# Strassen's seven products in the quantised FFN, and attention values transposed by DMA: an eight-core kernel on Trainium2

## The chip, the cores and the metric

The program runs on all 8 cores of one Trainium2 chip. Each core works on its own 2,048 of 16,384 tokens; the cores exchange nothing. The metric is the device time of the slowest core in microseconds (us), the median of several executions. A profiled execution gives the records of every engine on every core; the slowest core is the one shown.

## What is computed

```python
xn = _layernorm(x, axis=-1)
x = x + attention(xn, wq, wk, wv, wo) + ffn(xn, weight)

# attention: q, k, v = xn @ w.T, 16 heads of 128
scores  = einsum('bshd,bstd->bsht', q, k) / sqrt(128)   # heads against heads, token by token
weights = softmax(scores)
attn    = einsum('bsht,bstd->bshd', weights, v).reshape(b, s, 2048) @ wo.T

# ffn
w_scale = maximum(mean(abs(weight)), 1e-6)
w_quant = clip(round(weight / w_scale), -1, 1)
a_scale = max(abs(xn), axis=-1)
x_quant = clip(round(xn * (127 / a_scale)), -127, 127)
y = (x_quant @ w_quant.T) * (w_scale * a_scale / 127)
```

The attention is between the 16 heads of one token, never between tokens. Rotating q and k of the same token by the same angle changes no score, so the rotation is left out by the kernel. Quantised tokens are whole numbers up to 127, quantised weights are -1, 0 or 1.

## The kernel before, in words

A core's 2,048 tokens are two halves of 1,024, kept with channels on the 128 partitions: one half is 16 channel blocks x 1,024 tokens. Ten stages follow each other (L33): (half, projection) in the order (0,SQ) (0,SK) (0,SV) (1,SQ) (1,SK) (1,SV) (0,SO) (0,SF) (1,SO) (1,SF); SO is the output projection, SF the FFN. Every stage is 32 groups: 16 output blocks `ob` times two token tiles `t` of 512. A group (`project`, L410) is 16 matmuls 128x128 by 128x512 into one of four PSUM banks `mm`. 320 groups are 5,120 matmuls. A unit, the 128x2048 weights of one output block, serves two groups; there are five weight buffers `W`. GpSimd loads them (L870, cast from float32 on the way), SyncE (SP) those of the FFN (`f_load`, L312), which were quantised earlier and lie in DRAM as `wfq`.

Attention runs beside two of the stages (L35): half 0 beside (1,SQ), half 1 beside (0,SO). It is cut into 32 batches of 32 tokens; each group of such a stage is a step s. TensorE's step: `scores(s+2)`, `turn(s)` (four transposes of the normalised weights, L474, and four of the values, L477, into one bank), `mix(s-1)`, `project`. VectorE's: the maximum of the scores (L632), copy of the transposed 1,024 columns (L648), a piece of other work, reciprocal of the sums for batch s+2 (L641), eviction. ScalarE does the exponents (L817), GpSimd normalises batch s+2 (`norm`, L889). In (0,SO) the other work is `quantise_tile(s-1)` (L650: multiply L660, round L663, clip L665), then `o_out(s-1)` (L685), which adds the projection to the residual; GpSimd's program has `norm(s+2)` first and then `centre_residual(s)` (L903), which subtracts the mean from residual tile s, loaded by SP (`xr_load`, L317, after `mix(s-2)`). For half 0 there is one buffer for the centred tile, so centring waits for the quantising of the tile before (L898).

SP's program is one queue written out by hand (L336 to L395), in which each transfer may wait: what stands behind a waiting one waits too. Lists give the group at which a piece of other work is done: `XN_AT` normalises half 1's tokens in (0,SK) and (0,SV), `SUM_AT` sums the absolute FFN weights in 32 pieces of 128x1024 (from (0,SV) to (1,SQ)), after them `WS_AT` forms the mean by one matmul (L520), and `QUANT_AT` quantises the 32 pieces (L605, L608) up to (1,SV) and stores them.

In an FFN stage VectorE scales each group out of PSUM (`ffn_out`, L677), GpSimd adds it to the residual (`add_y`, L909), SP stores the tile (`out_store`) and, in half 0, loads residuals of half 1 (L390). After (0,SO) SP loads rows BA and BB for half 1 (L382); row S, the output scale, is loaded in (1,SQ) (L368) for half 0 and after (0,SF) for half 1.

## Time and profile before

| | us |
|---|---|
| median of 3 runs (lowest to highest) | 1209.02 (1208.91 to 1209.68) |
| the profiled execution | 1210.91 |
| its span, slowest of 8 cores | 1209.4 |
| spans of the eight cores | 1205.8 to 1209.4 |
| TensorE busy in the span | 1180.7 |
| VectorE, ScalarE, GpSimd busy | 561.3, 286.5, 350.0 |

All time is counted in the span of core 6, from its first to its last instruction. A row of the trace names the line of the kernel, the engine, the operation, output<-inputs, and in square brackets how long the engine had been idle before and who released it. "PE" is TensorE, "DVE" VectorE, "ACT" ScalarE, "POOL" GpSimd. Matmuls overlap in the pipeline, so the time of a run of them is read from one start to the next.

### The profile page before, as it was taken

To read this page: it belongs to the slowest core of one execution; us is meant where nothing else is said; L and a number is where in the kernel's file an instruction comes from. 1 tells how busy PE (TensorE), PEld (TensorE's weight loads), DVE (VectorE), ACT (ScalarE), POOL (GpSimd) and SP (SyncE) were. 2 spreads that over 40 slices of the span, in tenths; PEclk is the share of its full clock that TensorE was granted. 3 is DMA by queue.
4 is the path that set the end of the run, shared out by engine and by line. 5 is a ranking of instruction groups with operands and counts; after the bars stand their busy time and mean duration, and the time that the engine had idled before them with its cause. 6 is when DMAs were issued, how large, how long until landed. Compare 5 with 4: busy or idle time off the path is not lost.

```text
span 1209.4 us, 18598 instructions; the slowest of 8 cores (1205.8 to 1209.4 us)
## 1 busy us (share of the span) xinstructions
PE 1180.7 (98%) x6300; PEld 569.3 (47%) x6300; DVE 561.3 (46%) x857; ACT 286.5 (24%) x810; POOL 350.0 (29%) x358
## 2 busy tenths in 40 slices
PE   4899999999999999999999999999999999999998
PEld 2444444444445555544444445555544444444443
DVE  5468512222436665743433306878722248773221
ACT  5655300000005666500000005555300000000000
POOL 0010012322323232211111104555433354432333
PEclk9999999999999999999999999999999999999999
DMA  9499556567986887799899764555366695443442
GB/s 256 115 210 246 115 103 128 115 120 157 178 198 155 189 182 153 182 208 193 197 181 205 152 132 93 126 110 137 112 176 226 210 222 86 84 124 128 158 149 79
DMA packets 64123, 190.15 MB, mean 157 GB/s; under 512 B 7584, under 2 KB 7712, under 8 KB 61984
## 3 DMA queue, kind: packets, MB, share of 16 engines
q0 software_dynamic: 18432, 67.12, 34.9%
q1 hardware_dynamic: 45600, 121.85, 32.7%
q8 instruction: 53, 0.87, 0.3%
q14 instruction: 38, 0.31, 0.1%
HBM read 230.85 MB, written 25.20 MB: 212 GB/s over the span
## 4 chain that ended last, share of the span: by engine, by line
PE 95%; DMA 3%; SPq 0%; DVE 0%; issue 0%; POOLq 0%; DVEq 0%
PE mm L433 91%; DMA KV<-x 3%; PE av L487 1%; PE tr L474 1%; PE tr L477 1%; PE sc L458 1%; DMA W<-wq 1%; SPq L269 0%; DVE KV L624 0%; POOLq L937 0%; PE sc L405 0%; DVE G L677 0%; PE sc L452 0%; SPq L338 0%; SPq L337 0%
## 5 line engine op out<-in xcount | busy, mean ns | idle before, releaser
L433 PE MATMUL mm<-R,W 128*128 128x512 bf16 x5120 | 1119.0, 379 | 3.2 <-DMA W<-wq 2.8
L433 PEld LDWEIGHTS mm<-R,W 128*128 128x128 bf16 x5120 | 498.1, 98 | 591.6 <-issue 6.3
L624 DVE CAST KV<-mm 128x512 bf16<-128x512 f32 x64 | 44.3, 692 | 256.9 <-PE mm L433 256.9
L797 ACT ACTIVATE KV<-mm 128x512 bf16<-128x512 f32 x64 | 38.2, 597 | 384.3 <-PE mm L433 384.3
L677 DVE SCALAR_TENSOR_TENSOR G<-mm,wsc,S 128x512 f32<-128x512 f32 x64 | 48.0, 751 | 171.1 <-PE mm L433 171.1
L817 ACT ACTIVATE G<-sc,nmax 128x128 bf16<-128x128 f32 x256 | 90.7, 366 | 110.2 <-DVE nmax L632 100.5
L889 POOL TENSOR_TENSOR G<-G,rsum 128x512 bf16<-128x512 bf16 x64 | 66.3, 1037 | 154.0 <-DVE rsum L641 154.0
L909 POOL TENSOR_TENSOR KV<-KV,G 128x512 f32<-128x512 f32 x60 | 76.0, 1267 | 119.9 <-DVE G L677 119.6
L903 POOL TENSOR_TENSOR G<-KV,BA 128x512 f32<-128x512 f32 x60 | 75.6, 1268 | 25.7 <-DMA KV<-xr 17.8
L875 POOL DMA_DIRECT2D W<-wv x32 | 24.4, 762 | 171.7 <-PE mm L433 167.9
L660 DVE TENSOR_TENSOR G<-G,BB 128x512 f32<-128x512 f32 x64 | 58.7, 918 | 25.1 <-POOL G L903 24.4
L875 POOL DMA_DIRECT2D W<-wk x32 | 22.0, 688 | 165.3 <-PE mm L433 165.1
L632 DVE TENSOR_REDUCE nmax<-sc 128x4 f32<-128x512 f32 x64 | 44.1, 689 | 33.2 <-PE sc L458 33.0
L875 POOL DMA_DIRECT2D W<-wq x32 | 18.0, 564 | 131.7 <-PE mm L433 93.9
L817 ACT ACTIVATION_READ_ACCUMULATOR G<-sc,nmax 128x1 f32 x256 | 52.0, 203 | 0.0
L575 DVE TENSOR_TENSOR R<-G,BB 128x512 bf16<-128x512 f32 x32 | 25.5, 805 | 46.6 <-POOL G L882 46.6
L648 DVE COPY G<-tr 128x1024 bf16<-128x1024 bf16 x64 | 43.6, 682 | 1.2 <-PE tr L477 1.1
L529 DVE BATCH_NORM_STATS2 stats<-KV 128x6 f32<-128x512 f32 x64 | 39.9, 679 | 8.5 <-DMA KV<-x 8.4
L826 ACT ACTIVATE R<-av 128x512 bf16<-128x512 f32 x64 | 38.9, 608 | 12.9 <-PE av L487 12.8
L882 POOL TENSOR_TENSOR G<-G,BA 128x512 f32<-128x512 f32 x32 | 40.6, 1275 | 0.6
L685 DVE TENSOR_TENSOR KV<-mm,KV 128x512 f32<-128x512 f32 x60 | 40.4, 674 | 0.2 <-issue 0.2
L875 POOL DMA_DIRECT2D W<-wo x32 | 18.6, 581 | 72.4 <-PE mm L433 65.3
(65 smaller groups left out, 582.4 us busy)
## 6 DMA issues: line engine op xcount, KB each, us to landing
G<-wf SPq DMA_DIRECT2D x37, 512.0 KB, 6.9
KV<-x SPq DMA_DIRECT2D x16, 1024.0 KB, 11.6
W<-wq POOLq DMA_DIRECT2D x32, 512.0 KB, 7.6
W<-wk POOLq DMA_DIRECT2D x32, 512.0 KB, 6.8
W<-wv POOLq DMA_DIRECT2D x32, 512.0 KB, 7.1
W<-wo POOLq DMA_DIRECT2D x32, 512.0 KB, 5.2
W<-wfq SPq DMA_DIRECT2D x32, 512.0 KB, 3.7
KV<-xr SPq DMA_DIRECT2D x60, 256.0 KB, 3.3
```

Source lines behind the costliest of these rows:

```text
L433: m = e.matmul(mm[n % 4][:], W[u % NW][:, c * 128:(c + 1) * 128], mov, start=(c == 0), stop=(c == KC - 1))
L624: e.tensor_copy(qk_out(h, stg_, ob, t), bank_view(n, stg_)).then_inc(v_ev, 1)
L632: e.tensor_reduce(nmax[:, n % 4, :], sc[b % 2][:].rearrange("p (j c) -> p j c", c=128), axis=AX.X, op=ALU.max, negate=True).then_inc(v_mx, 1)
L648: e.tensor_copy(ATV[b % 2], tr[:]).then_inc(v_tr, 1)
L660: e.tensor_tensor(buf, buf, BB[:, t * 512:(t + 1) * 512], ALU.mult).then_inc(v_dq, 1)
L677: e.scalar_tensor_tensor(tb[s % 2], mm[n % 4][:], wsc[:, 0:1], S[:, (s % 2) * 512:(s % 2 + 1) * 512], ALU.mult, ALU.mult).then_inc(v_ev, 1)
L817: m = e.activation(Abuf[b % 3][:, j * 128:(j + 1) * 128], sc[b % 2][:, j * 128:(j + 1) * 128], AF.Exp, bias=nmax[:, n % 4, j:j + 1], accum ...
L875: e.dma_start(out=W[u % NW][:], in_=w_in[stg_][u % NOB]).then_inc(d_w[u % NW], 16)
L882: e.tensor_tensor(xt[i % 2], xt[i % 2], BA[:, i // 16 * 512:i // 16 * 512 + 512], ALU.add).then_inc(g_xn, 1)
L889: e.tensor_tensor(A, A, rsum[:, n % 4, :].unsqueeze(2).to_broadcast([128, 4, 128]), ALU.mult).then_inc(g_norm, 1)
L903: e.tensor_tensor(tb[s % 2 if h else 0], y_tile(s), BA[:, (s % 2) * 512:(s % 2 + 1) * 512], ALU.add).then_inc(g_d, 1)
L909: e.tensor_tensor(y_tile(s), y_tile(s), tb[s % 2], ALU.add).then_inc(g_y, 1)
```

## The change

1. **FFN by seven products.** The 1,024 x 2,048 quantised tokens and the 2,048 x 2,048 quantised weights are cut in two along tokens, channels and outputs. Instead of eight products of quarters, seven are formed (Winograd's form of Strassen's scheme) from sums and differences of quarters. A stage SF is now 56 products `(b, m)`, m from 1 to 7, b one of eight output blocks of a quarter, each 8 matmuls of 128x128 by 128x512. All values stay whole numbers that bfloat16 holds. Products 4 and 7 are accumulated in PSUM on top of product 2, and 3 and 6 on top of 5, between evictions; the sum M2 + M5 - M1 is kept in SBUF (`fbuf`) by a copy on ScalarE (`keep_m2`) and two VectorE adds, and products 7 and 6 add it.
2. **Token sums beside the first products.** VectorE forms the fourth, first and sixth operand in 12 instructions of 128x1024 bf16, GpSimd the third and seventh in 16 of 128x512, at the start of either FFN stage. The order `SEQ` puts products 2, 5, 4, 3 of three blocks first.
3. **Weight factors.** GpSimd forms five sums or differences for each quad of quantised pieces; SP stores seven factors of 256 KB for each quad. The sums of absolute weights move to (0,SK) and (0,SV), their matmul to the end of (0,SV), quantising to (1,SQ) to (1,SV) at each 2.75th group.
4. **Values of the second attention by DMA.** In (0,SO) TensorE no longer transposes the values; SP issues `dma_start_transpose` of 128x512 for each batch into one of two buffers `VT`, behind the residual load of the same step. VectorE copies 512 columns in place of 1,024. The first two transfers wait for the last evictions of (1,SV) and stand in front of the first residual load.
5. **Two buffers for the centred tile** in half 0 (`tq`), so centring waits for the tile two before.
6. Twelve residual tiles of half 1 are loaded in (0,SF) in place of 24, the others in (1,SO). Row S is loaded at the start of (0,SF).

The core of the diff:

```diff
+SEQ = [(b, m) for m in (2, 5, 4, 3) for b in range(3)]
+SEQ += [(0, 1), (1, 1), (0, 6), (1, 6), (0, 7), (1, 7), (2, 1), (2, 6), (2, 7)]
+SEQ += [(b, m) for b in range(3, 8) for m in (2, 5, 1, 4, 3, 7, 6)]
...
-SUM_AT = [INDEX[0, SV, 6 + p, 0] for p in range(10)]
-SUM_AT += [first(1, SQ) + s for s in range(22)]
-WS_AT = first(1, SQ) + 23
-QUANT_AT = [first(1, SQ) + 26 + k for k in range(6)]
-QUANT_AT += [first(1, SK) + 2 * k for k in range(26)]
+SUM_AT = [first(0, SK) + 8 + (5 * p) // 3 for p in range(32)]
+WS_AT = first(0, SK) + 62
+QUANT_AT = [first(1, SQ) + 1 + (11 * k) // 4 for k in range(32)]
...
+        def turn_values(h, b):
+            n = h * NBATCH + b
+            if b == 0:
+                for g in range(4):
+                    k = INDEX[h, SV, NOB - 1, 1] - g
+                    e.wait_ge(evictor(k), EVICTED[k])
...
+            if h == 1 and b < 2:
+                e.wait_ge(p_av, NBATCH)
+            elif n >= 2:
+                e.wait_ge(p_av, n - 1)
+            e.dma_start_transpose(VT[b % 2].rearrange("p (g d) -> p g d", d=128),
+                                  KV3[:, b, 1, :]).then_inc(d_vt[b % 2], 16)
...
         load_row(BB, QFACTOR, 0, d_BB)
+        turn_values(1, 0)
+        turn_values(1, 1)
         for h in range(2):
             for s in range(NBATCH):
-                if h == 0 or s >= NBATCH - AHEAD:
+                if h == 0 or s >= 12:
                     xr_load(h, s)
+                if h == 0 and s >= 2:
+                    turn_values(1, s)
...
+        def product(h, q):
+            b, m = SEQ[q]
+            u = unit(h, SF, q)
+            i = h * 8 + b
+            bank = M1_BANKS[b % 2] if m == 1 else BANKS[b % 3][m in (5, 3, 6)]
...
+            if m == 4:
+                e.wait_ge(a_c2, i + 1)
+            elif m == 3:
+                e.wait_ge(v_e, i + 1)
+            elif m == 7:
+                e.wait_ge(v_y[0], i + 1)
+            elif m == 6:
+                e.wait_ge(v_y[1], i + 1)
+            for c in range(8):
+                if b == 0:
+                    key, of, each, more = {
+                        2: (v_xq, NBATCH, 2, 1), 5: (v_xq, NBATCH, 2, 18), 4: (v_x4, 8, 1, 1),
+                        3: (g_x3, 8, 1, 1), 1: (v_x1, 8, 1, 1), 6: (v_x6, 8, 1, 1),
+                        7: (g_x7, 8, 1, 1)}[m]
+                    e.wait_ge(key, h * of + each * c + more)
...
+                at = (q % 2) * 1024 + c * 128
+                r = e.matmul(bank, W[u % NW][:, at:at + 128], mov,
+                             start=(c == 0 and m in (1, 2, 5)), stop=(c == 7),
+                             skip_group_check=True)
...
-            for j in range(4):
-                m = e.transpose(tr[:, 512 + j * 128:512 + (j + 1) * 128],
-                                KV3[:, b, 1, j * 128:(j + 1) * 128], ident[:])
+            if h == 0:
+                for j in range(4):
+                    m = e.transpose(tr[:, 512 + j * 128:512 + (j + 1) * 128],
+                                    KV3[:, b, 1, j * 128:(j + 1) * 128], ident[:])
...
+            if m == 5:
+                e.wait_ge(a_c2, i + 1)
+                e.tensor_tensor(fb, B, fb, ALU.add).then_inc(v_e, 1)
+                return
+            if m == 1:
+                e.wait_ge(v_e, i + 1)
+                e.tensor_tensor(fb, M1_BANKS[b % 2], fb, ALU.subtract).then_inc(v_f, 1)
+                return
...
+            if y >= 2:
+                e.wait_ge(g_y, y - 1)
+            to = tb[y % 2]
+            if m in (4, 3):
+                e.scalar_tensor_tensor(to, A if m == 4 else B, wsc[:, 0:1], row,
+                                       ALU.mult, ALU.mult).then_inc(v_y[k], 1)
+                return
+            e.wait_ge(v_f, i + 1)
+            e.tensor_tensor(to, A if m == 7 else B, fb, ALU.add).then_inc(v_y[k], 1)
+            e.wait_ge(v_y[k], i + 1)
+            e.scalar_tensor_tensor(to, to, wsc[:, 0:1], row, ALU.mult, ALU.mult
+                                   ).then_inc(v_g, 1)
...
-                ffn_out(h, 2 * ob + t)
+                if ob == 0:
+                    for k in range(4):
+                        sum_tokens(h, 4, k)
+                ffn_out(h, ob)
+                if 3 <= ob < 7:
+                    sum_tokens(h, 1, ob - 3)
+                if 8 <= ob < 12:
+                    sum_tokens(h, 6, ob - 8)
...
-            if h == 0 and s >= 1:
-                e.wait_ge(v_xq, s)
+            elif h == 0:
+                e.wait_ge(v_xq, s - 1)
...
+                if ob == 0:
+                    for c in range(8):
+                        sum_tokens_3(h, c)
+                if SEQ[ob][1] in Y_AT:
+                    add_y(h, ob)
+                if 6 <= ob < 12:
+                    sum_tokens_7(h, ob - 6)
+                elif ob == 12:
+                    sum_tokens_7(h, 6)
+                    sum_tokens_7(h, 7)
```

## Rows read from the trace of the kernel before

**Rows 1.** The page: TensorE's busy time, and the chain that ended last, by engine.
```profile
PE 1180.7 (98%) x6300; PEld 569.3 (47%) x6300; DVE 561.3 (46%) x857; ACT 286.5 (24%) x810; POOL 350.0 (29%) x358
...
PE 95%; DMA 3%; SPq 0%; DVE 0%; issue 0%; POOLq 0%; DVEq 0%
```

**Rows 2.** Waits of TensorE: who waited <- for whom: us in total, times, longest.
```profile
PE mm L433 <- DMA W<-wq: 2.8, 2, 2.0
...
PE av L487 <- DVE wsc L596: 0.4, 1, 0.4
```

**Rows 3.** Windows of (0,SK), (1,SK), (0,SO), (0,SF): busy us by engine, clock, DMA share, GB/s.
```profile
123.00:233.00 110.00, 110.00 (x511) 49.83 (x510) 29.55 (x45) 17.06 (x27) 21.18 (x26) 1.00 0.59 114
...
514.00:623.00 109.00, 109.00 (x507) 49.42 (x506) 42.09 (x48) 9.56 (x16) 14.51 (x15) 1.00 0.91 196
...
734.00:873.00 139.00, 138.50 (x1013) 78.11 (x1014) 108.70 (x218) 74.44 (x299) 77.72 (x75) 1.00 0.50 118
873.00:983.00 110.00, 110.00 (x513) 49.83 (x511) 25.42 (x35) 0.60 (x1) 41.75 (x36) 1.00 0.72 204
```

**Rows 4.** The chain of waits in (1,SQ): start, us; two successive steps' projections.
```profile
451.54 3.45 PE mm L433 x16
...
455.88 3.45 PE mm L433 x16
```

**Rows 5.** Groups by line and shape (mean ns), and one line alone (min/median/max ns).
```profile
L909 POOL TENSOR_TENSOR KV<-KV,G 128x512 f32<-128x512 f32 x60 | 76.0, 1267 | 119.9 <-DVE G L677 119.6 <-issue 0.2
...
L677 DVE SCALAR_TENSOR_TENSOR G<-mm,wsc,S 128x512 f32<-128x512 f32 x64 | 48.0, 751 | 171.1 <-PE mm L433 171.1
...
L648 DVE COPY G<-tr 128x1024 bf16<-128x1024 bf16 x64 | 43.6, 682 | 1.2 <-PE tr L477 1.1
...
L685 DVE TENSOR_TENSOR KV<-mm,KV 128x512 f32<-128x512 f32 x60 | 40.4, 674 | 0.2 <-issue 0.2
...
L660 DVE TENSOR_TENSOR G<-G,BB x64: 681/693/1671, 740.2 to 1092.9; 128x512 f32<-128x512 f32 x64
```

**Rows 6.** Timeline (start, us) of (0,SO): its beginning, second and last norm, FFN's start.
```profile
733.29 0.39 PE L458 MATMUL sc<-KV,R 128*128 128x128 bf16 x4
...
734.50 0.38 PE L474 MATMUL tr<-ident_s,G 128*128 128x128 bf16 x4 [0.83 <-DVE KV L624]
...
742.15 1.04 POOL L889 TENSOR_TENSOR G<-G,rsum 128x512 bf16<-128x512 bf16 x1 [2.76 <-DVE rsum L641]
...
864.38 1.04 POOL L889 TENSOR_TENSOR G<-G,rsum 128x512 bf16<-128x512 bf16 x1 [2.09 <-DVE rsum L641]
...
872.92 2.32 PE L433 MATMUL mm<-R,W 128*128 128x512 bf16 x10
```

**Rows 7.** Timeline of one step in the middle of (0,SO), GpSimd and VectorE.
```profile
803.23 1.04 POOL L889 TENSOR_TENSOR G<-G,rsum 128x512 bf16<-128x512 bf16 x1 [2.09 <-DVE rsum L641]
...
804.23 1.27 POOL L903 TENSOR_TENSOR G<-KV,BA 128x512 f32<-128x512 f32 x1
...
805.60 0.69 DVE L660 TENSOR_TENSOR G<-G,BB 128x512 f32<-128x512 f32 x1
...
806.40 0.43 DVE L663 TENSOR_SCALAR G<-G 128x512 f32<-128x512 f32 x1
...
806.93 0.43 DVE L665 TENSOR_SCALAR R<-G 128x512 bf16<-128x512 f32 x1
...
807.27 0.17 DVE L641 RECIPROCAL rsum<-sums 128x4 f32<-128x4 f32 x1
...
807.60 1.03 POOL L889 TENSOR_TENSOR G<-G,rsum 128x512 bf16<-128x512 bf16 x1 [1.57 <-DVE rsum L641]
```

**Rows 8.** DMA: residual loads (us to landing), and line 282's broadcast rows, min/median/max.
```profile
KV<-xr SPq DMA_DIRECT2D x60, 256.0 KB, 3.3
...
DMA to landing us min/median/max: 6.6/8.7/13.8
```

**Rows 9.** Timeline: the last scaling of the kernel.
```profile
1204.78 0.75 DVE L677 SCALAR_TENSOR_TENSOR G<-mm,wsc,S 128x512 f32<-128x512 f32 x1 [2.70 <-PE mm L433]
```

More of the change, by code:

```diff
@@ L42 @@
         GROUPS += [(0, SQ, ob, t) for ob in range(NW, NOB) for t in range(2)]
+    elif _st == SF:
+        GROUPS += [(_h, SF, q, 0) for q in range(NPROD)]
     else:
@@ L211, in build_nc @@
     v_ev = sem("v_ev")
+    a_c2 = sem("a_c2")
+    v_e = sem("v_e")
+    v_f = sem("v_f")
+    v_y = [sem(f"v_y{i}") for i in range(4)]
+    v_g = sem("v_g")
+    v_x1 = sem("v_x1")
+    v_x6 = sem("v_x6")
+    v_t = sem("v_t")
+    g_q = sem("g_q")
+    v_x4 = sem("v_x4")
+    g_x3 = sem("g_x3")
+    g_x7 = sem("g_x7")
     v_mx = sem("v_mx")
@@ new lines, in quad_stores, with finish_quad @@
+        def quad_stores(k):
+            b = k // 4
+            e.wait_ge(v_wq, 2 * k + 2)
+            if k % 4 == 0:
+                factor_store(b, 3, quad[0], 0)
+            elif k % 4 == 1:
+                factor_store(b, 4, quad[1], 1)
+            elif k % 4 == 2:
+                e.wait_ge(g_q, 5 * b + 1)
+                factor_store(b, 1, csum, 4)
+            else:
+                e.wait_ge(g_q, 5 * b + 2)
+                factor_store(b, 7, quad[2], 2)
+        def finish_quad(b):
+            e.wait_ge(g_q, 5 * b + 3)
+            factor_store(b, 6, quad[3], 3)
+            e.wait_ge(g_q, 5 * b + 4)
+            factor_store(b, 2, quad[0], 0)
+            e.wait_ge(g_q, 5 * b + 5)
+            factor_store(b, 5, quad[1], 1)
@@ L466, in turn @@
             e.wait_ge(g_norm, n + 1)
-            if b == 0:
+            if b == 0 and h == 0:
                 for g in range(2):
@@ L511, in tensor_prog @@
                 if s >= 1:
-                    if n == WS_AT + 1:
-                        e.wait_ge(v_ws, 1)
                     mix(ah, s - 1)
-            project(n)
+            if stg_ == SF:
+                product(h, ob)
+            else:
+                project(n)
             if n == WS_AT:
                 e.wait_ge(v_wa, 33)
-                e.wait_ge(a_av, n - first(1, SQ))
+                e.wait_ge(a_xt, 8)
                 e.matmul(av[:, 0:1], ones, wacc[:, 32:33], start=True, stop=True
@@ L821, in exponent, with keep_m2 @@
             m.then_inc(a_exp, 1)
+        def keep_m2(h, q):
+            b, m = SEQ[q]
+            i = h * 8 + b
+            e.wait_ge(p_mm, INDEX[h, SF, q, 0] + 1)
+            if b < 2:
+                e.wait_ge(p_av, 2 * NBATCH)
+            elif b == 2:
+                e.wait_ge(g_d, (h + 1) * NBATCH)
+            p = earlier(h, b)
+            if p is not None:
+                e.wait_ge(v_y[2], p + 1)
+                e.wait_ge(v_y[3], p + 1)
+            e.activation(fbuf[b % 3], BANKS[b % 3][0], AF.Copy).then_inc(a_c2, 1)
         def mixed(h, b):
```

339 lines of the change are left out of this document (246 added, 93 removed).

## The prediction, made before the changed kernel ran

> **What bounds the kernel now.** I read the page first: TensorE is busy for 98% of the span, and the chain of work that ended last is 95% TensorE [rows 1]. Then the waits of TensorE: after the start-up they are a few single ones below 3 us, among them 0.4 us for the weight scale [rows 2]. So nearly every matmul taken away shortens the kernel, as long as the other engines keep pace with a TensorE that does less. That "as long as" is the question, so the windows by stage came next [rows 3]: VectorE is busy 109 of 139 us in the first output stage (0,SO), and the DMA engines are at 0.72 in (0,SF) and 0.91 in (1,SK), which move other data beside the weights. Steps are in [rows 4]: in a stage with attention one step is 455.88 - 451.54 = 4.34 to 4.35 us, 3.45 of it the 16 projection matmuls (0.2156 each); the other 0.90 are four groups of four small matmuls, 0.225 a group. Waits of each step's instructions add nothing visible to that sum.
>
> **Seven products.** Before, an FFN stage has 32 groups x 16 = 512 matmuls; after, 56 products x 8 = 448. 2 x 64 x 0.2156 = 27.6 us leave TensorE. What is new must hide: per block of seven products (12.07 us) VectorE has two adds from PSUM (0.67), two scalings from PSUM (0.75), and for the last two products an add and a scaling (1.42 each): 5.7 us. GpSimd has four adds of 1.27: 5.1 us [rows 5]. In the steady blocks product 7 needs the eviction of product 4, which ended 1.72 us before and takes 0.75 plus hops, so it is ready about 0.8 us early; 6 behind 3 is the same. No loss there. ScalarE's copy of product 2 has 3.4 us.
>
> The first 21 products are tight, since the token sums stand there. GpSimd: eight sums of 128x512 (bf16, nearest row 1.04 [rows 7]) until about 8.6 us into the stage, then from 13 us twelve adds of 1.27 interleaved with eight more sums: 12 to 29.2 us without a gap. Product (0,7) starts at 16 x 1.725 = 27.6 and wants the eighth sum 1.5 us later, at 29.1. VectorE's twelve sums of 128x1024 bf16 have no row. Lower bound 0.68, the 128x1024 bf16 copy in [rows 5]; upper bound 1.2, twice the 512-element add less its overhead. On top, the add whose two inputs both lie in SBUF goes from 0.69 to as much as 1.67 us [rows 5], in places where GpSimd is working, so a sum beside a busy GpSimd can cost about 1 us more. With 1.6 us for each under cover of GpSimd, product (0,6), which wants its last sum near 25.5 us, gets it at 25.0. I take 0.5 us of stall for each FFN stage, bounds 0 and 5: 1.0 us in all. The Trainium skill ("VectorE: DVE Perf Modes", rules for kernel authors) says that a dense bf16 tensor_tensor from SBUF to SBUF runs at twice the rate; by that rule the sums sit at the lower bound, no run here shows it yet, and the sum would lose 0.5 to 1 us of its stalls.
>
> **Second attention: one group of transposes less.** (0,SO) falls by 32 x 0.225 = 7.2 us of matmuls, to 4.12 us a step, and turn(1,0) no longer waits for the last eviction of (1,SV), 0.83 us [rows 6]. If only TensorE counted, that is 8.0 us. But there is a loop over two other engines [rows 7]: normalise the weights (GpSimd, 1.00 to the next start), centre a residual tile (GpSimd, 1.37 until VectorE starts), quantise (0.80 + 0.53 + 0.34), reciprocal for the next step (0.33), and again. Its round is 807.60 - 803.23 = 4.37 us, and 864.38 - 742.15 = 122.2 us for 28 rounds [rows 6, 7]: the loop already sets itself, and stands only just beside TensorE's 4.35. The change keeps the order in both programs. Two buffers remove a wait (centring tile s on quantising s-1) that the order implies anyway, because the reciprocal stands behind the quantising and the centring behind the normalising. The copy that shrinks from 1024 to 512 columns is outside the loop. So normalised weights come every 4.37 us for a TensorE that wants them every 4.12; what it has in hand at the start, near 4 us, is used up, and then it waits.
>
> Working: T0 = 733.29, the first scores of the stage. The loop's second norm began at T0 + 8.9, its last at T0 + 131.1, and the FFN began at 872.92 = T0 + 139.6 [rows 6]. After the change turn(31) follows its norm at once: 1.04 + 0.1 hop, turn 0.22, mix 0.22, project 3.45, mix 0.22 = 5.25 us from that norm's start to the FFN. The stage then is x + 122.2 + 5.25, x being where the second norm starts. x moves, since the residual loads now stand behind two transposing transfers in SP's queue, and those wait for the last evictions (T0 + 1.2). Three issues of 0.4 bring the first residual's issue to T0 + 2.0; landing takes 3.3 [rows 8], I add 0.7 for the transfers in front: T0 + 6.0. Centring 1.37, quantising until the norm 2.0: x = 9.4. The stage is 137.0, a gain of 2.7 us. Bounds: residuals in time, x = 8.2, gain 3.9; two slow transfers in front, x = 12, gain 0.1. The stall of mix(0) for its first turned values (issue T0 + 1.2, wanted T0 + 4.3) disappears in the same slack.
>
> What a transposing transfer costs is shown by no row. Bounds: 2 us, under the 3.3 of a residual of twice the bytes, and 13.8 us, the slowest of the broadcast rows [rows 8]; I take 3 us as it is 128 KB between SBUF and SBUF, nearest in kind to the residual. Each has about two steps, 8.2 to 8.7 us, from its issue to its use. The Trainium skill ("VectorE: DVE Perf Modes", the three transpose paths) gives 1309 ns for a 128x128 transpose by DMA and prefers TensorE where PSUM will do; four in a row are, as an estimate, 5.2 us. That changes the start of the stage and is a rival below.
>
> **The rest.** The weight-scale matmul moves to the end of (0,SV), and its 0.4 us wait goes [rows 2]: -0.4. Weight sums move into (0,SK), (0,SV): 32 loads of 512 KB in 52 groups. VectorE has room (30 of 110 us busy there), the DMA engines less: written, W 76 + tokens 43 + pieces 91 = 210 GB/s, against 196 at a share of 0.91 in (1,SK) [rows 3]. That makes 0.98. Cover: five weight buffers, 34 us, and 10 us between the last piece and the matmul that wants it; I charge 0.2, bounds 0 and 8. GpSimd makes five weight factors a quad (2 x 1.04 each), three of them at once: 6.2 us in front of the next norm in (1,SQ), which has about 1.2 us to spare, twice: 0.3, bounds 0 and 3. The FFN's weights are 512 KB each 3.45 us instead of each 6.9: with stores and residuals about 255 GB/s, a share of 0.90 at (0,SF)'s 204 per 0.72 [rows 3]. A load is issued at least 8 us ahead, and a residual of half the bytes lands in 3.3 [rows 8]: nothing, and 3 us if the queue slips. Scaling row S is loaded at FFN start + 1, lands in 6.6 to 13.8, median 8.7 [rows 8], and is wanted at 12.1: nothing. Tail: last product, add 0.67, hop, then the scaling in SBUF instead of the one step [rows 9], partly beside GpSimd's add: +1.1, bounds 0.8 and 2.
>
> **Sum.** -27.6 - 2.7 - 0.4 + 1.0 + 0.2 + 0.3 + 1.1 = -28.1 us. The profiled execution took 1210.9 (span 1209.4), the median of the runs is 1209.0; from the first comes 1182.8, from the median 1180.9. I forecast 1181.
>
> **Rivals.**
> (a) The FFN's start stalls: sums of 1.9 us each, the last at 29.9 for a product that wants it at 25.5, in both halves, +8.6 in place of +1.0: 1188.6. For it: the 1.67 us maximum. Against: bf16 at double rate in the copy. 0.14.
> (b) The first transposing transfers hold the residuals back. With 5.2 us for each of two, x becomes 1.2 + 0.4 + 10.4 + 3.3 + 1.4 + 2.0 = 18.7, and the loop never wins it back: 9.3 above my x of 9.4, 1190. 0.11.
> (c) DMA saturates in (0,SK) and (0,SV), 10% short: 17 us of delay less 10 of cover, +7: 1188. 0.08.
> (d) The loop gives way (centring ahead of the norm somewhere, or faster steps): all 8.0 us come, 1175.7. Against: 28 equal rounds. 0.07.
> (e) Slower than before. Place: mix(s) in (0,SO) waiting for its turned values. Two buffers mean that transfer s is issued after mix(s-2), so two steps cannot be shorter than landing + 0.7 us. Above 8 us of landing it costs time; 28 us are lost when a step grows by 0.94, two steps to 10.6, landing 9.9 us. With 12 us a step is 6.35, 30 x 1.98 = +59: 1240. For it: broadcasts that take up to 13.8 us. Against: four times the bytes, from DRAM. 0.05.
> The forecast keeps 0.50, between 1178 and 1185; 0.05 is for what I have not seen.
>
> **Range and chances.** 1176 to 1191 holds the forecast and (a) to (c), and most of (d); outside are (e), the unseen and edges. A measurement of this kernel can tell about 0.2% (2.4 us) from no change. Faster 0.94, same 0.01, slower 0.05.
>
> **What would show it.** FFN stages of 96.6 us plus a stall below 1 us near product (0,6) or (0,7); TensorE waiting for GpSimd's norm in front of the transposes, from about the middle of (0,SO) on, some 4 to 5 us in all, and a round there of still 4.37 us; residual centring that waits for its DMA at that stage's start; DMA share near 1 in (0,SK). Wrong would be: waits of mix for the turned values in every step, no waits in (0,SO) at all, or TensorE waiting for weights.

## The result, and the profile of the changed kernel

The median is 1215.29 us over 13 executions, against 1209.55 us for the kernel before over 13 executions on the same chip. Four of the first 13 and one of the second ran longer on a die with a lower clock; such executions are left out of every ratio in this document and of the medians of the experiments, and without them the changed kernel's median is 1211.95 us, from 1209.84 to 1215.74. The ratio is 1.0028, with a 95% interval of 1.0019 to 1.0036: the change makes the kernel slower by 0.3%, where 1181 us was forecast. The profiled execution took 1215.6 us, its span 1214.1 us; it is one of the longer ones.

The page of the changed kernel, first its busy times, then its chain of work that ended last:

```profile
span 1214.1 us, 18978 instructions; the slowest of 8 cores (1198.2 to 1214.1 us)
...
PE 1159.4 (95%) x6044; PEld 552.4 (45%) x6044; DVE 630.1 (52%) x945; ACT 296.0 (24%) x826; POOL 473.6 (39%) x430
...
PE 76%; DMA 10%; DVE 4%; POOL 4%; issue 4%; SPq 1%; ACT 1%; DVEq 0%; POOLq 0%; ACTq 0%
```

Against [rows 1], TensorE has 256 instructions fewer and is busy for 21 us less, yet the span grew by 5 us. Its part of the last chain fell from 95% to 76%; the rest is DMA, VectorE and GpSimd. Also new is the distance between the cores: 15.9 us, where it was 3.6. Core 0, at 1198.2 us, is 8.9 us faster than it was. The metric takes the slowest.

So the saving is there, and waits have eaten it. The waits of TensorE on core 7, the slowest (who waited <- for whom: us in total, times, longest):

```profile
PE av L701 <- DMA G<-KV: 11.0, 5, 4.1
PE sc L640 <- POOL R L1236: 7.1, 6, 1.7
PE mm L591 <- DVE G L954: 3.0, 1, 3.0
...
PE sc L640 <- DVE R L909: 2.3, 2, 2.0
```

In this order: `mix` waits for values that the DMA transposes; a product waits for GpSimd's seventh token sum; a projection waits for the eviction of a bank; a product waits for VectorE's sixth token sum. None of the four stands in [rows 2].

The table gives where they fall: the length of a stage, from the first projection or product matmul of the stage to that of the next, worked out from the starts of these matmuls on each core. "Forecast" is the prediction in this measure. Cores whose matmul records are incomplete are left out, here and below. (0,SO) stands together with the stage ahead of it, since the wait that went there moved the border by 1.2 us.

| us | (1,SV) + (0,SO) | (0,SF) | (1,SO) | (1,SF) | tail |
|---|---|---|---|---|---|
| before, all | 112.6 + 138.0 = 250.6 | 110.5 | 110.5 | 110.5 | 4.9 |
| forecast | 247.9 | 97.2 | 110.5 | 97.2 | 6.0 |
| after, core 0 | 111.4 + 141.6 = 253.0 | 105.4 | 110.5 | 104.2 | 6.0 |
| after, core 1 | 111.4 + 142.8 = 254.2 | 106.3 | 118.7 | 103.5 | 6.0 |
| after, core 7 | 111.4 + 147.8 = 259.2 | 106.2 | 115.4 | 102.9 | 6.0 |

On cores 3, 5 and 6 the four columns lie between 253.4 and 254.7, 105.3 and 106.2, 117.3 and 118.7, 102.5 and 103.5 us, so core 7 stands out in the first and the FFN stages are alike on all. Of the other stages (0,SK) and (1,SK) took 110.5 us and (0,SV) 113.1, as forecast; (1,SQ), which was 138.7, took 138.1 to 138.9 us, on core 7 139.8. On core 7 the four columns are 11.3, 9.0, 4.9 and 5.7 us over the forecast, 30.9 together; 1182.8 + 30.9 is 1213.7 of the 1215.6 measured. The rest is about 1 us in (1,SQ) and 0.9 in the start-up, which varies by some us between cores and executions in either kernel.

**The beginning of (0,SO)**, timeline of core 7 (start, us; in brackets the idle time before and who released it):

```profile
735.36 0.39 PE L666 MATMUL sc<-KV,R 128*128 128x128 bf16 x4
...
736.65 3.29 SPq L449 DMA_TRANSPOSE G<-KV  x2
...
740.00 1.04 SPq L468 DMA_DIRECT2D G<-xr  x2
...
743.93 0.57 PE L701 MATMUL av<-G 128*128 128x128 bf16 x4 [4.06 <-DMA G<-KV]
...
744.29 5.15 PE L591 MATMUL mm<-R,W 128*128 128x512 bf16 x16
...
745.01 1.26 POOL L1201 TENSOR_TENSOR G<-G,BA 128x512 f32<-128x512 f32 x1 [4.79 <-DMA G<-xr]
...
748.51 1.04 POOL L1182 TENSOR_TENSOR G<-G,rsum 128x512 bf16<-128x512 bf16 x1 [2.23 <-DVE rsum L860]
...
761.66 0.59 PE L701 MATMUL av<-G 128*128 128x128 bf16 x4 [3.52 <-DMA G<-KV]
...
770.17 1.04 POOL L1182 TENSOR_TENSOR G<-G,rsum 128x512 bf16<-128x512 bf16 x1 [6.32 <-DVE rsum L860]
...
872.28 1.04 POOL L1182 TENSOR_TENSOR G<-G,rsum 128x512 bf16<-128x512 bf16 x1 [2.09 <-DVE rsum L860]
...
876.64 1.04 POOL L1182 TENSOR_TENSOR G<-G,rsum 128x512 bf16<-128x512 bf16 x1 [2.09 <-DVE rsum L860]
```

The two transposing transfers hold SP's queue for 3.3 us; the residuals are issued at T0 + 4.6 (T0 = 735.36) and land at T0 + 9.65. The norm that the prediction called the second begins at T0 + 13.15. That norm stood at T0 + 8.9 before [rows 6]. The first `mix` waits 4.06 us for its transfer. The round of the loop is again 876.64 - 872.28 = 4.36 us [rows 7], so what is late stays late. On this core three of the 28 rounds are longer, by 6.0 us in all: the longest, 8.57 us up to 770.17, follows a `mix` that waited 3.52 us for its transfer. From the last norm to the FFN's first product (883.56 in the timeline of TensorE) are 6.9 us. So the stage is 13.15 + 28 x 4.36 + 6.0 + 6.9 = 148.1 us from T0. On core 0, where `mix` waited only 0.3 us, it is 13.12 + 122.05 + 6.9 = 142.1. On the other six cores that norm begins at T0 + 13.4 to T0 + 14.7.

What one such transfer costs (all on line 449; duration of its issue ns min/median/max, and its landing):

```profile
L449 SPq DMA_TRANSPOSE G<-KV x32: 1173/1174/2914, 736.7 to 876.7; - x32
...
DMA to landing us min/median/max: 2.8/5.0/10.9
```

**The start of (0,SF)**, which begins at 883.56 on core 7; timeline, first of GpSimd, then of VectorE (one row) and TensorE:

```profile
883.11 11.46 POOL L1229 TENSOR_TENSOR R<-R 128x512 bf16<-128x512 bf16 x8
...
900.13 1.58 POOL L1248 TENSOR_TENSOR KV<-KV,G 128x512 f32<-128x512 f32 x1 [5.55 <-DVE G L940]
...
902.78 1.71 POOL L1248 TENSOR_TENSOR KV<-KV,G 128x512 f32<-128x512 f32 x1
904.46 1.15 POOL L1236 TENSOR_TENSOR R<-R 128x512 bf16<-128x512 bf16 x1
905.57 1.71 POOL L1248 TENSOR_TENSOR KV<-KV,G 128x512 f32<-128x512 f32 x1
...
915.65 3.87 POOL L1236 TENSOR_TENSOR R<-R 128x512 bf16<-128x512 bf16 x3
...
904.60 0.75 DVE L940 SCALAR_TENSOR_TENSOR G<-sc,wsc,S 128x512 f32<-128x512 f32 x1 [1.23 <-POOL KV L1248]
...
911.87 0.59 PE L640 MATMUL sc<-R,W 128*128 128x512 bf16 x2 [2.03 <-DVE R L909]
...
916.94 0.38 PE L640 MATMUL sc<-R,W 128*128 128x512 bf16 x1 [1.68 <-POOL R L1236]
...
920.04 3.62 PE L640 MATMUL tr<-R,W 128*128 128x512 bf16 x8
```

GpSimd needs 905.57 - 902.78 = 2.79 us for an add and a seventh sum, one pair for each product of 1.725 us. The add takes 1.71 us here and 1.27 where VectorE is not at its sums. The eight third sums took 1.43 each. Between them and the first add GpSimd stood for 5.55 us, waiting for VectorE's first scaling, so the adds began 16.6 us into the stage. The last seventh sum ends at 919.5, which is 36.0 us into the stage; the forecast was 29.2. Product (0,7) takes from 914.02 to 920.04, 6.0 us for eight matmuls, and (0,6) had waited 2.0 just before, for VectorE's sixth sum. VectorE was held up by GpSimd there: a scaling writes into a buffer that an add of GpSimd must have read, and VectorE stood for 1.23 us before the scaling at 904.60 and before the two that follow it.

**The clock.** After these waits TensorE is slower for a while: the eight matmuls from 920.04 to the next row of that timeline at 923.45 are 0.43 us each, where one takes 0.2156 [rows 4]. Windows of core 7 by engine, with the granted clock, the DMA share and GB/s at the end of the row: ahead of the waits and right behind them:

```profile
896.00:904.00 8.00, 8.00 (x38) 3.67 (x38) 6.80 (x11) 0.00 (x0) 3.87 (x3) 1.00 0.50 192
918.00:926.00 8.00, 6.92 (x19) 2.61 (x20) 2.94 (x4) 0.00 (x0) 5.63 (x6) 0.57 0.79 205
```

A granted clock of 0.57 as a mean is a stretch that is mostly at the lower of the two levels, 1.2 GHz. From 920.04 to 929.35 the 32 matmuls took 9.3 us and not 6.9: 2.4 us that no wait shows. The same follows the wait in (0,SO) above: 16 matmuls from 744.29 last 5.15 us, in place of 3.62 in that modelled form. The first wait here, of 2.03 us up to 911.87, has no such stretch behind it: eight matmuls from 912.30 take 1.72 us.

**The start of (1,SO)**, core 1. First its timeline, then its DMA issues between 972 and 1004 us (count, KB each, median us to landing):

```profile
976.67 1.00 SPq L390 DMA_DIRECT2D BA<-rows  x1
...
981.72 13.98 PE L591 MATMUL mm<-R,W 128*128 128x512 bf16 x64
...
996.99 2.47 POOL L1201 TENSOR_TENSOR G<-G,BA 128x512 f32<-128x512 f32 x2 [11.15 <-DMA BA<-rows]
...
1001.83 4.46 PE L591 MATMUL mm<-R,W 128*128 128x512 bf16 x11 [6.13 <-DVE G L954]
```

```profile
KV<-xr SPq DMA_DIRECT2D x7, 256.0 KB, 8.8
...
BA<-rows SPq DMA_DIRECT2D x1, 512.0 KB, 20.1
```

Row BA, the means of half 1, is loaded only behind product (6,6) of (0,SF), since its first 512 columns serve as the third `fbuf` until then. It is issued at 976.67 and lands 20.1 us later, in a stretch where residuals take 8.8 us and not 3.3 [rows 8]. GpSimd's centring stands for 11.15 us, VectorE evicts late, and TensorE, after 64 matmuls into the four banks, stands for 6.13 us in front of its fifth group. On core 0, which issued the row at 971.6, it landed in 13.9 us, and the stage took 110.5 us.

### The profile page after: what moved, and what is told of

It reads as the page before. It is cut to its first block, busy times and chain, and to the rows that moved or that the text cites. A ratio compares the mean times of both kernels' runs of the same rounds, so it can differ in the third digit from the quotient of the medians.

```text
span 1214.1 us, 18978 instructions; the slowest of 8 cores (1198.2 to 1214.1 us)
## 1 busy us (share of the span) xinstructions
PE 1159.4 (95%) x6044; PEld 552.4 (45%) x6044; DVE 630.1 (52%) x945; ACT 296.0 (24%) x826; POOL 473.6 (39%) x430
## 4 chain that ended last, share of the span: by engine, by line
PE 76%; DMA 10%; DVE 4%; POOL 4%; issue 4%; SPq 1%; ACT 1%; DVEq 0%; POOLq 0%; ACTq 0%
PE mm L591 63%; PE mm L640 4%; DMA G<-KV 4%; PE sc L640 3%; DMA KV<-x 3%; PE tr L640 2%; DMA BA<-rows 1%; POOL R L1236 1%; PE av L640 1%; PE av L701 1%; POOL G L1201 1%; DMA wfq<-BB 1%; PE sc L666 1%; POOL KV L1248 1%; PE tr L682 1%
## 5 line engine op out<-in xcount | busy, mean ns | idle before, releaser
L591 PE MATMUL mm<-R,W 128*128 128x512 bf16 x4096 | 902.3, 381 | 5.9 <-DVE G L954 3.0
L591 PEld LDWEIGHTS mm<-R,W 128*128 128x128 bf16 x4096 | 398.7, 98 | 477.1 <-issue 14.5
L1248 POOL TENSOR_TENSOR KV<-KV,G 128x512 f32<-128x512 f32 x60 | 80.2, 1337 | 85.1 <-DVE G L940 55.6
L640 PE MATMUL sc<-R,W 128*128 128x512 bf16 x288 | 67.5, 380 | 9.5 <-POOL R L1236 7.1
L640 PE MATMUL mm<-R,W 128*128 128x512 bf16 x320 | 73.9, 385 | 0.0
L1168 POOL DMA_DIRECT2D W<-wk x32 | 19.5, 610 | 138.4 <-PE mm L591 138.3
L1168 POOL DMA_DIRECT2D W<-wv x32 | 21.1, 661 | 134.2 <-PE mm L591 134.2
L1201 POOL TENSOR_TENSOR G<-KV,BA 128x512 f32<-128x512 f32 x45 | 56.8, 1266 | 36.1 <-DMA KV<-xr 20.0
L882 DVE TENSOR_TENSOR G<-G,BB 128x512 f32<-128x512 f32 x48 | 51.2, 1066 | 31.8 <-POOL G L1201 31.7
L1112 ACT ACTIVATE G<-sc 128x512 f32<-128x512 f32 x6 | 3.6, 597 | 231.2 <-PE sc L640 231.2
L640 PEld LDWEIGHTS mm<-R,W 128*128 128x128 bf16 x320 | 31.9, 100 | 39.5 <-issue 3.0
L640 PEld LDWEIGHTS sc<-R,W 128*128 128x128 bf16 x288 | 28.1, 98 | 46.0 <-issue 14.0
## 6 DMA issues: line engine op xcount, KB each, us to landing
KV<-x SPq DMA_DIRECT2D x16, 1024.0 KB, 11.9
```

Source lines behind the costliest of these rows:

```text
L591: m = e.matmul(mm[n % 4][:], W[u % NW][:, c * 128:(c + 1) * 128], mov, start=(c == 0), stop=(c == KC - 1))
L640: r = e.matmul(bank, W[u % NW][:, at:at + 128], mov, start=(c == 0 and m in (1, 2, 5)), stop=(c == 7), skip_group_check=True)
L882: e.tensor_tensor(buf, buf, BB[:, t * 512:(t + 1) * 512], ALU.mult).then_inc(v_dq, 1)
L1168: e.dma_start(out=W[u % NW][:], in_=w_in[stg_][ob]).then_inc(d_w[u % NW], 16)
L1201: e.tensor_tensor(tq[h][s % 2], y_tile(s), BA[:, (s % 2) * 512:(s % 2 + 1) * 512], ALU.add).then_inc(g_d, 1)
L1248: e.tensor_tensor(y_tile(s), y_tile(s), tb[y % 2], ALU.add).then_inc(g_y, 1)
```

## The experiments

Kernels that are compared ran on one chip and share the runs of the kernel before: its median was 1211.09 us beside the first four here, and 1209.56 or 1209.57 beside those that mend several things. The changed kernel was measured apart from them, so they are set against it by their ratios.

**The values of the second attention back on TensorE**, all else as in the change.

```diff
-        turn_values(1, 0)
-        turn_values(1, 1)
...
-                if h == 0 and s >= 2:
-                    turn_values(1, s)
...
-            if h == 0:
+            if True:
                 for j in range(4):
                     m = e.transpose(tr[:, 512 + j * 128:512 + (j + 1) * 128],
```

> The changed kernel with one part undone: TensorE transposes the values of the second attention again, no transposing transfers. Theory (stages): the changed kernel loses in four separate places, (0,SO), the start of either FFN, and the start of (1,SO); this run touches the first alone. (0,SO), 141.6 to 147.8 us in the changed kernel by core and 138.0 before, comes back to 137 to 138.5 on every core, as its residuals are no longer behind transfers and the 4.37 us loop stands beside a 4.35 us step; the FFN stages keep about 106 and 103 us. Whole: 1204 to 1209. Rival (DMA load): the transfers disturb the stages behind them too; then (0,SF) and (1,SO) get shorter as well, and the whole is below 1200.

Measured: 1208.87 us, ratio 0.9981 (0.997 to 0.9992), against 1.0028 for the change. (1,SV) + (0,SO) is 112.6 + 138.0 us on every core, as before the change and 2.4 to 8.6 us under the changed kernel's three rows above. (0,SF) stays at 102.2 to 106.8, (1,SO) at 111.4 to 120.3, (1,SF) at 103.3 to 104.1. So everything that (0,SO) lost came with the transfers, and none of the other three losses goes with them.

**Row BA loaded at the start of (0,SF)**, with the third `fbuf` in free token columns.

```diff
-    fbuf = [G[:, 512:1024], G[:, 1024:1536], BA[:, 0:512]]
+    fb2 = [R[1][:, 12288:13312].bitcast(F32), R[2][:, 12288:13312].bitcast(F32)]
...
+                load_row(BA, NEGMEAN, 1, d_BA)
...
-                if h == 0 and (b, m) == (6, 6):
-                    e.wait_ge(v_y[2], 6)
-                    e.wait_ge(v_y[3], 6)
-                    load_row(BA, NEGMEAN, 1, d_BA)
```

> The changed kernel with the row of means for half 1 (BA) loaded at the start of (0,SF), as in the kernel before; the third buffer of the kept sums, which lay in BA, lies in the unused end of the token-sum tensor. Theory (stages): on most cores the first groups of (1,SO) wait since the centring of residuals waits for this row, which took 20 us to land at the crowded end of (0,SF); (1,SO), 115 to 119 us on seven cores, comes back to 110.5 on all, the other stages stay. Whole: 1204 to 1209, and less spread between cores. Rival (crowded DMA): the row was only the last of several late things (residuals, weights); then (1,SO) stays above 113.

Measured: 1210.10 us, ratio 0.9984 (0.9967 to 1.0). (1,SO) is 110.5 us on all six cores that can be read, where the change had up to 118.7. The late row is the whole cause of that stage's loss. The whole missed the 1204 to 1209 expected, and the cores are still 11.7 us apart: (0,SO) was 142.1 to 148.3 us and (0,SF) 103.6 to 109.4.

**The seventh token sum on VectorE**, in four instructions of 128x1024 in place of GpSimd's eight.

```diff
+            elif which == 7:
+                e.wait_ge(v_x4, 8 * h + 2 * k + 2)
+                e.wait_ge(v_x1, 8 * h + 2 * k + 2)
+                e.tensor_tensor(xs[:, X7, c, :], x21, xs[:, X1, c, :], ALU.add
+                                ).then_inc(v_x7, 2)
...
+                for k in {7: (0,), 12: (1, 2), 13: (3,)}.get(ob, ()):
+                    sum_tokens(h, 7, k)
...
-                if 6 <= ob < 12:
-                    sum_tokens_7(h, ob - 6)
```

> The changed kernel with the seventh operand's sums on VectorE (4 of 128x1024) in place of GpSimd (8 of 128x512 in either FFN stage). Theory (GpSimd paces the first 21 products: an add of 1.7 us and a sum of 1.15 us for each product of 1.725 us): (0,SF) falls from 105 to 106 us to below 99, (1,SF) from 103 to below 99, the waits for GpSimd's sums are gone and with them the stretches at half clock behind them. Whole: 1200 to 1204. Rival (VectorE is as late): VectorE's sums get late in turn, the waits move to its sixth and seventh operand and each FFN stage keeps over 102 us.

Measured: 1200.11 us, ratio 0.9907 (0.9892 to 0.9922). (0,SF) is 97.3 to 98.8 us, (1,SF) 96.7; the forecast was 97.2 for both. Timeline of GpSimd on core 3 at the start of (0,SF):

```profile
891.63 4.93 POOL L1248 TENSOR_TENSOR KV<-KV,G 128x512 f32<-128x512 f32 x3 [5.55 <-DVE G L945]
```

The adds begin as late in the stage as in the change, behind the same wait of 5.55 us, and are nearly as long, 1.64 us on average. They still fit into a product of 1.725 us, and a sum of 1.15 beside each does not. No product waits for a sum any more, VectorE's sixth included. So it is GpSimd's load that stalled the products, on both engines' sums. (1,SO) is 114.8 to 120.9 us here: its row is as late as before.

**The first two residuals ahead of the transposing transfers** in SP's queue.

```diff
+        xr_load(0, 0)
+        xr_load(0, 1)
         turn_values(1, 0)
         turn_values(1, 1)
...
-                if h == 0 or s >= 12:
+                if (h == 0 and s >= 2) or s >= 12:
```

> The changed kernel with the first two residual loads of (0,SO) issued in front of the first two transposing transfers. Theory (start of the loop): the loop of 4.37 us rounds starts where the first residual lands; it was 9.6 us into the stage on core 0 and is at hand now, so the second norm starts near 9 in place of 13 us, and (0,SO) is 3 to 4 us shorter on each core, 138 to 144. Whole: 1208 to 1212. Rival (transfers of values): the stage is set by the values' landing (2.8 to 10.9 us, median 5.0), and the gain is below 1 us.

Measured: 1211.92 us, ratio 1.0008 (0.999 to 1.0025). In the profiled execution (0,SO) is 136.9 to 137.1 us on five cores and 141.8 on core 1. Timeline of core 7, where the first scores begin at 730.01, first GpSimd, then one step and the last transposes:

```profile
738.34 1.04 POOL L1184 TENSOR_TENSOR G<-G,rsum 128x512 bf16<-128x512 bf16 x1 [2.23 <-DVE rsum L862]
...
860.39 1.04 POOL L1184 TENSOR_TENSOR G<-G,rsum 128x512 bf16<-128x512 bf16 x1 [2.09 <-DVE rsum L862]
...
845.59 0.61 ACT L1119 ACTIVATE R<-av 128x512 bf16<-128x512 f32 x1
...
846.00 0.39 PE L684 MATMUL tr<-ident_s,G 128*128 128x128 bf16 x4
...
846.45 0.38 PE L703 MATMUL av<-G 128*128 128x128 bf16 x4
...
863.19 0.39 PE L684 MATMUL tr<-ident_s,G 128*128 128x128 bf16 x4
```

The second norm is at T0 + 8.3, the lower bound of the prediction, and 28 equal rounds later, 122.05 us, comes the last. With 6.9 us behind it the stage is 137.3 us from T0, against a forecast of 137.0. That the place in the queue set the start of the loop is so shown. How the loop holds TensorE is another matter: the last norm ends at 861.43 and its transposes start at 863.19, so TensorE does not wait for the norm. In a step of 4.36 us it loses its time in front of `mix`, which starts 0.45 us behind the transposes in place of 0.22, just after ScalarE's copy of the product before (845.59 + 0.61). That copy stands in ScalarE's program behind the exponents, and those behind VectorE's maximum. The whole kernel gained less than the stage: the interval overlaps that of the change (1.0019 to 1.0036). In the profiled execution (1,SO) is again 111.8 to 118.9 us and (0,SF) 103.6 to 106.4, and a core's sum hangs on these too. On core 1 one round is 9.25 us (up to 766.3): a late transfer within the stage, which this edit does not touch. By its norms core 6, whose stage cannot be read, lost 5.3 us in the same way.

**Three edits together, values on TensorE** (the first, second and third kernel above in one).

> The edits of the first three experiments together: values transposed by TensorE again, row of means early, seventh sums on VectorE; what is left of the change are the seven products and the moved weight work. Theory (four separate places): stages (0,SO) 138.0, (0,SF) 96.7 to 97.5, (1,SO) 110.5, (1,SF) 96.7 us, granted clock at least 0.998. 27.6 us of products less 1.1 us of tail: 26 to 27 us below the kernel before in the same job. Rival (another limit behind them, such as DMA share in the FFN): over 5 us of waits remain, a gain below 21 us.

Measured: 1183.14 us (1182.55 to 1184.63), ratio 0.9783 (0.9768 to 0.9798): 2.2% faster than the kernel before. The span, and the waits of TensorE on its slowest core:

```profile
span 1182.1 us, 19109 instructions; the slowest of 8 cores (1178.0 to 1182.1 us)
```

```profile
PE tr L677 <- DVE KV L836: 1.5, 2, 0.8
PE av L635 <- DMA W<-wfq: 1.3, 2, 0.7
```

Behind the start-up no wait is longer than 0.8 us, and the cores are 4.1 us apart. The stages are 138.0, 96.7 (98.4 on core 4), 110.5 and 96.7 us. This is what the seven products are worth: -27.6 of matmuls, +1.1 of tail and -0.4 for the weight scale are -26.9, and -26.4 us were measured.

**Three edits together, values by DMA** (residuals first, row BA early, seventh sum on VectorE).

> Values by DMA, with the first two residuals in front, row of means early, seventh sums on VectorE. Theory (the loop of 4.37 us a round sets (0,SO)): (0,SO) near 137 us, 1 us below e5_mended_values_on_tensor in spite of 7 us less on TensorE; TensorE waits in its second half for the normalised weights or what hangs on them; whole 27 to 28 us below the kernel before. Rival (the loop does not bind, values' transfers do): (0,SO) away from 137, either way, with waits of mix for its transfers.

Measured: 1184.51 us, ratio 0.9793 (0.9777 to 0.9809), 25.1 us below the kernel before, where 27 to 28 were expected. (0,SO) is 136.9 to 137.3 us on five cores and 140.3 on core 7. The transfers bring about 2.3 us in the two stages together (248.3 against 250.6), and core 7, where seven came late, gives back 3.4. Nothing is left that the measurement can tell from values on TensorE.

**One buffer for the centred tile**, the kernel above otherwise.

```diff
-    tq = [[tb[0], S[:, 0:512]], tb]
+    tq = [[tb[0], tb[0]], tb]
...
-                e.wait_ge(v_xq, s - 1)
+                e.wait_ge(v_xq, s)
```

> As e8_mended with the second buffer for tiles to quantise taken away again (half 0 centres into one buffer and waits for the quantising of the tile before). Theory (the order of the programs implies that wait): no difference to e8_mended, within 1 us, in (0,SO) and in the whole. Rival (the buffer helps): (0,SO) grows by more than 2 us.

Measured: 1187.67 us, from 1182.31 to 1191.56, ratio 0.9796 (0.977 to 0.9822); the profiled execution is the longest of these three, so the whole does not settle whether one buffer costs anything. I had expected no difference beyond 1 us. On cores 4, 5 and 7 (0,SO) is 137.0, 137.0 and 136.9 us, exactly as with two buffers: the second one does nothing there. On cores 1, 2 and 3 it is 150.5, 143.4 and 145.9, and `mix` waits 11.9, 8.6 and 9.6 us for transfers that landed in up to 12.3 us. Whether one buffer makes such lateness worse this run cannot say; the changed kernel, with two, had an 11.0 of the same kind on core 7.

**Four buffers for the turned values**, issued two steps earlier.

```diff
-                e.wait_ge(p_av, n - 1)
-            e.dma_start_transpose(VT[b % 2].rearrange("p (g d) -> p g d", d=128),
+                e.wait_ge(p_av, n - 3)
+            e.dma_start_transpose(VT[b % 4].rearrange("p (g d) -> p g d", d=128),
...
-                if h == 0 and s >= 2:
-                    turn_values(1, s)
+                if h == 0 and 2 <= s < NBATCH - 2:
+                    turn_values(1, s + 2)
```

> As e8_mended, with four buffers for transposed values in place of two, so each transfer is issued four steps before its use. Theory (a transfer that takes up to 11 us has only two steps of 4.1 to 4.4 us): no wait of TensorE for a transfer beyond the first two, (0,SO) at 137 us on every core, spread between cores smaller than in e8_mended and e9_mended_one_buffer (137 to 150); the 4.37 us loop still sets the stage, so it does not fall below 136. Rival (the transfers are slow since they queue behind residuals and each other): with more in flight they land later still, and waits stay.

Measured: 1183.27 us (1182.0 to 1185.87), ratio 0.979 (0.9774 to 0.9807). `mix` waits once on each core, 0.7 to 2.0 us for one of the first transfers, and never later in the stage; with two, core 7 of the kernel of three edits with values by DMA waited seven times, 7.1 us in all. (0,SO) is 136.8 to 137.4 us, on core 4 139.5, where one round is longer by 2.4 us. Timeline of core 4, TensorE, VectorE, GpSimd:

```profile
740.66 0.38 PE L707 MATMUL av<-G 128*128 128x128 bf16 x4 [2.03 <-DMA G<-KV]
...
740.89 5.30 PE L597 MATMUL mm<-R,W 128*128 128x512 bf16 x16
...
746.59 0.69 DVE L857 TENSOR_REDUCE nmax<-sc 128x4 f32<-128x512 f32 x1 [3.47 <-PE sc L672]
...
749.50 1.04 POOL L1195 TENSOR_TENSOR G<-G,rsum 128x512 bf16<-128x512 bf16 x1 [4.55 <-DMA KV<-xr]
```

`mix` had waited 2.03 us for its transfer, the 16 matmuls behind it took 5.1 us in place of 3.45 (granted clock 0.66 from 741 to 746), so the next scores came late, VectorE's maximum stood for 3.47 us, and the norm followed. The last row names a residual that landed at 749.40, but a norm waits only for VectorE's reciprocal, which starts at 749.19, 0.31 us ahead of the norm, as in the steps before (0.31 and 0.33). So two more steps of lead cover every landing within the stage in this execution, and not those of its start, where the issue itself waits for the last evictions of (1,SV). It is no faster than values on TensorE.

**Centring ahead of the norm**, to break the loop of 4.37 us: with transfers, and with values on TensorE.

```diff
+            if stg_ == SO and h == 0 and ob + t > 0:
+                centre_residual(h, 2 * ob + t)
...
-            if stg_ == SO:
+            if stg_ == SO and (h == 1 or ob + t == 0):
```

> As e8_mended, with one edit more: in (0,SO) GpSimd centres residual s before it normalises batch s+2, so that the two buffers are used and the chain from quantising over the norm to centring is cut. Theory (loop): (0,SO) falls from 137 to 131 to 133 us, a step is 4.12 us, unless values land later than two steps; whole 32 to 34 us below the kernel before. Rival (transfers): their landing, median 5.0 us with a maximum of 10.9 for 8.2 us of room, takes it back, (0,SO) stays over 135.

> As e5_mended_values_on_tensor (values transposed by TensorE), with GpSimd centring residual s ahead of normalising batch s+2. In e7_mended_centre_first this order made VectorE's multiply run beside GpSimd's centring, 1.5 to 2.2 us in place of 0.7, and the stage 137 to 141 us where 131 to 133 was expected. Theory (VectorE takes 4.4 us a step that way whoever transposes): (0,SO) 139 to 142 us against 138.0 in e5, whole 1 to 4 us above e5. Rival (the transfers of values alone kept e7 from its 131 us): (0,SO) stays at 138.0, TensorE never waits.

Measured with transfers: 1185.67 us, ratio 0.9798 (0.9783 to 0.9813), (0,SO) 137.3 to 141.0 us, where 131 to 133 was expected: not one of the 7 us that TensorE could save. Timeline of two steps of core 7, GpSimd and VectorE:

```profile
804.98 0.66 DVE L960 TENSOR_TENSOR KV<-mm,KV 128x512 f32<-128x512 f32 x1
...
809.09 0.66 DVE L960 TENSOR_TENSOR KV<-mm,KV 128x512 f32<-128x512 f32 x1
...
810.59 2.15 DVE L883 TENSOR_TENSOR S<-S,BB 128x512 f32<-128x512 f32 x1
810.91 1.27 POOL L1209 TENSOR_TENSOR G<-KV,BA 128x512 f32<-128x512 f32 x1
...
813.82 0.66 DVE L960 TENSOR_TENSOR KV<-mm,KV 128x512 f32<-128x512 f32 x1
```

The multiply of the quantising now runs beside GpSimd's centring and takes 2.15 us in place of 0.69 [rows 7], in every second step 1.53; from one eviction to the next are 4.11 and 4.73 us, 4.42 on average. The loop over two engines is gone, and VectorE alone, busy for 38.1 of 40 us from 770 to 810, is as slow.

Measured with values on TensorE: 1183.19 us, ratio 0.9789 (0.9774 to 0.9803), (0,SO) 138.3 to 138.6 us. My theory had expected 139 to 142, the rival 138.0; neither came. The multiply in (0,SO), on core 3 (min/median/max ns), first in this kernel:

```profile
L872 DVE TENSOR_TENSOR G<-G,BB x16: 680/1266/1274, 738.0 to 868.1; 128x512 f32<-128x512 f32 x16
```

and in the same kernel with the norm first:

```profile
L872 DVE TENSOR_TENSOR G<-G,BB x16: 681/692/848, 735.3 to 865.7; 128x512 f32<-128x512 f32 x16
```

It is longer by 0.57 us without any transfer, so the lengthening comes with GpSimd's work. Only 0.3 to 0.6 us reach the stage, as a step of TensorE has 4.35 us here. How much of the up to 4 us in the kernel with transfers comes from the longer multiply and how much from the transfers stays open.

## Why the prediction was wrong, by its own steps

**What held.** The 27.6 us are there ((1,SF) is 96.7 us in all seven kernels above with the seventh sum moved), as are the loop's round of 4.37 us (4.36 measured), the gain of the wait in `turn(1,0)`, the +1.1 us of tail (4.9 to 6.0), the bf16 sums at 0.67 where GpSimd is at rest, and no harm from the weight sums: (0,SK) is 110.5 us, and rival (c) did not come. That the loop sets (0,SO) from the moment the first residual lands held too, and with residuals first the stage is what I forecast, within 0.4 us. That agreement is in part luck, as two errors cancel in it: the norm is earlier, 8.3 in place of 9.4, and from the last norm to the FFN are 6.9 us and not 5.25, because a projection is still under way when that norm is done. The wait I named as the sign, TensorE in front of the transposes for 4 to 5 us in all, did not come: the loop reaches TensorE through VectorE's maximum and ScalarE's copy, in front of `mix`. (What I called Winograd's form above is Strassen's own: in the code each operand is a sum or difference of two quarters, five of tokens and five of weights.)

**"Three issues of 0.4", "I add 0.7 for the transfers in front".** These are the sizes that failed in (0,SO). An issue is 1.17 us at the least, two were 2.6 to 3.9, and landing took 4.8 to 6.6 us for a residual behind them, not 4.0: x = 13.1 in place of 9.4 on cores 0 and 7, 3.7 us, and up to 14.7 on the others. I took the price of an issue from ordinary loads. Rival (b) names this mechanism, with x = 18.7.

**"I take 3 us" for a transposing transfer.** The median was 5.0 us on core 7, 4.5 on core 0, the maximum 10.9. The Trainium skill ("VectorE: DVE Perf Modes", the three transpose paths) gives 1309 ns for 128x128, by which four are 5.2 us as an estimate; the trace agrees in the median. But the median was never the danger: two buffers cover 8 us, and the tail lies above that on some cores. Rival (e) has the mechanism, and its "above 8 us of landing" fits the rows (10.9 on core 7, 6.6 on core 0, which hardly waited); it came in five waits on one core, which lengthened its rounds by 6.0 us, and not in each step; the other cores waited one to three times, 0.3 to 5.0 us in all.

**"0.5 us of stall for each FFN stage".** This step failed most: 9.0 and 5.7 us on core 7. I bounded the sums of VectorE from both sides, up to 1.6 us under cover of GpSimd, and left those of GpSimd at 1.04 and its adds at 1.27, the lengths they had beside an idle VectorE. The third sums took 1.43, the seventh 1.15 to 1.65 and the adds 1.58 to 1.76. A budget that I had summed to end at 29.2, 0.1 us behind its need, ended at 36.0. Of these 6.8 us, 3.6 are the late start, 16.6 in place of 13: VectorE came to its first scaling late, since its last work of (0,SO) and its own four sums, 1.19 us each, were lengthened beside GpSimd's. The other 3.2 are the longer adds and sums. (My text says that twelve adds stand in that stretch; 12 x 1.27 + 8 x 1.04 would end near 36.6. In the program six of the twelve stand ahead of the last sum, and 29.2 fits six. It also calls the row of 1.67 us an add; it is the multiply of the quantising.) Moving the seventh sum alone brought the stage to 97.3 to 98.8 us, so the late start by itself costs little. Rival (a) stands at the right place with half the price: (0,6) did wait for VectorE's sixth sum, 2.0 us, but the engine that set the pace was GpSimd. The Trainium skill ("SBUF — State Buffer", SBUF: two separate sides) calls the port pair that VectorE and GpSimd share an exclusive lock that is held for a whole instruction. The traces agree that both sides pay: 1.27 became 1.71 on GpSimd in the change, 0.69 became 2.15 on VectorE with centring first.

**A load that was not priced.** I priced row S and left out row BA, which moves behind product (6,6). It cost up to 8.2 us (110.5 to 118.7 on core 1, 4.9 on core 7).

**What a wait costs beyond itself.** No step had the clock. The groups of waits shown above were followed by matmuls of 0.43 us, which cost 1.5 to 2.4 us each time.

**The range.** The small sum of stalls (1.0 + 0.2 + 0.3 = 1.5 us) rested on work that just fitted. I gave each mishap a chance of its own, as a rival to the others, and three of them, (a), (b) and (e), came together in part, on top of a term left out; the slowest of eight cores then collects the worst landing of each.

## What to carry to other kernels

Where a stage is filled to within a few per cent by two engines that use the same memory, price both of them at their lengths beside each other, not at those they have alone. A transfer on a queue that is in order costs its issue to all behind it, and here those behind it also landed later: put what a loop waits for first. And when work leaves the bounding engine, the saving shows only once every small wait behind it is gone: here 28 us of matmuls were worth nothing with the losses of four stages left, 11 with the FFN stages mended, and 26.4 with all.
